# Second pass of the down product: four of z's seven sums loaded per unit instead of six, sums 6 and 7 made on VectorE

## What was changed

In units 9 to 15 only sums 4, 3, 2 and 5 are loaded. Sum 6 is made as sum 2 minus sum 1 over sum 2, and sum 7 as sum 5 minus sum 1 over sum 5. The four places go round from unit to unit: the next unit's sum 4 is loaded over sum 1, once sum 7 is made, sum 3 over sum 4, and sum 2 over sum 7. One semaphore counts the three sums that VectorE makes per unit. At the end of the kernel two loads on GpSimd's queue (`YL`, `XL01`) change places, and `XL01` moves.

```diff
 def z_slots():
...
-            else:
-                slot[n, m] = {3: 3, 5: 3, 2: 0, 7: 0, 1: 2, 6: 2, 4: 1}[m]
+        if n >= 9:
+            a, b, c, d = (slot[n - 1, 4], slot[n - 1, 3], slot[n - 1, 2], slot[n - 1, 1]) if n > 9 else (3, 0, 2, 1)
+            slot |= {(n, 3): a, (n, 5): a, (n, 7): a, (n, 2): b, (n, 6): b, (n, 1): c, (n, 4): d}
...
-          + [(n, m) for n in range(9, NDN) for m in (3, 4, 2, 5, 7, 6)])
+          + [(9, 3), (9, 4), (9, 2), (9, 5)]
+          + [(n, m) for n in range(10, NDN) for m in (4, 3, 2, 5)])
...
-        X01, XL01 = placed("X01", 1024, F32, 26624), placed("XL01", 1024, F32, 5632)
+        X01, XL01 = placed("X01", 1024, F32, 26624), placed("XL01", 1024, F32, 11264)
...
         def sync_z(e, n, m):
...
-            elif m in (3, 4, 2):
-                e.wait_ge(d_mm, dn_mm(n - 1, {3: 5, 4: 4, 2: 7}[m]))
+            elif m == 4:
+                e.wait_ge(sz_rdy, 3 * (n - 9))
+            elif m in (3, 2):
+                e.wait_ge(d_mm, dn_mm(n - 1, 4 if m == 3 else 7))
             else:
-                e.wait_ge(d_mm, dn_mm(n, {5: 3, 7: 2, 6: 1}[m]))
-                if m == 5:
-                    e.wait_ge(s1_rdy, n - 8)
+                e.wait_ge(d_mm, dn_mm(n, 3))
+                e.wait_ge(sz_rdy, 3 * (n - 9) + 1)
...
         def pool_program(e):
...
-                            e.wait_ge(d_mm, dn_mm(15, 5))
+                            e.wait_ge(sz_rdy, 3 * 7)
                             pool_xt(e, 15, 1)
...
                         e.wait_ge(d_mm, dn_mm(15, 4))
+                        e.dma_start(YL[:], y_d[rows(dn_tiles(15)[1]), 0:1024]).then_inc(yl_ld, 16)
+                        e.wait_ge(d_mm, dn_mm(15, 7))
                         pool_x01(e, 15)
-                        e.wait_ge(d_mm, dn_mm(15, 7))
-                        e.dma_start(YL[:], y_d[rows(dn_tiles(15)[1]), 0:1024]).then_inc(yl_ld, 16)
...
         def dve_unit_last(e, n):
...
             e.tensor_tensor(ZZ[ZSLOT[n, 1]][:], ZZ[ZSLOT[n, 3]][:], ZZ[ZSLOT[n, 4]][:], ALU.add
-                            ).then_inc(s1_rdy, 1)
+                            ).then_inc(sz_rdy, 1)
...
             e.tensor_tensor(CY[:], CX[:], dbank(n, 1), ALU.add).then_inc(e_t, 1)
+            e.wait_ge(sz_rdy, 3 * (n - 9) + 1)
+            e.tensor_tensor(ZZ[ZSLOT[n, 6]][:], ZZ[ZSLOT[n, 2]][:], ZZ[ZSLOT[n, 1]][:], ALU.subtract
+                            ).then_inc(sz_rdy, 1)
             e.wait_ge(e_t, n + 1)
             e.wait_ge(d_mm, dn_mm(n, 5))
             e.tensor_tensor(CX[:], CX[:], dbank(n, 5), ALU.subtract).then_inc(e_x, 1)
+            e.tensor_tensor(ZZ[ZSLOT[n, 7]][:], ZZ[ZSLOT[n, 5]][:], ZZ[ZSLOT[n, 1]][:], ALU.subtract
+                            ).then_inc(sz_rdy, 1)
...
         def pe_dprod(e, n, m):
-            if n >= 9 and m == 1:
-                e.wait_ge(s1_rdy, n - 8)
+            if n >= 9 and m in (1, 6, 7):
+                e.wait_ge(sz_rdy, 3 * (n - 9) + {1: 1, 6: 2, 7: 3}[m])
             else:
                 e.wait_ge(zz_ld[ZSLOT[n, m]], 16 * z_loaded(n, m))
```

More of the change, by code:

```diff
@@ L400, in build_program @@
         yb, y_w, y_w2 = sems("yb", 4), sems("y_w", 4), sems("y_w2", 4)
-        z9_ld, s1_rdy = sems("z9_ld", 2), sem("s1_rdy")
+        z9_ld, sz_rdy = sems("z9_ld", 2), sem("sz_rdy")
         y_ld, xt_ld, x01_ld, xl_ld = sems("y_ld", 4), sems("xt_ld", 2), sem("x01_ld"), sems("xl_ld", 2)
```

## The computation

```python
x = L0_attn_x                                    # [8, 2048, 2048] f32
x = x + _layernorm(attn(_layernorm(x), w_qkv, w_out))
gate = silu(_qlinear(h, wq_gate, s_gate))        # h = _layernorm(x), HID = 5632
up = _qlinear(h, wq_up, s_up)
x = x + _layernorm(_qlinear(gate * up, wq_down, s_down))   # the down product, to 2048 columns
# _qlinear: W = (wq - 128) * scale[:, None];  x @ W.T
```

## The kernel as it stood

| what | value |
|---|---|
| time, median of 3 (lowest, highest) | 2806.05 us (2805.97, 2811.42) |
| profiled execution: time, span of its slowest core (core 2) | 2805.28 us, 2803.8 us |
| spans of the eight cores | 2794.0 us (core 5) to 2803.8 us (core 2) |
| core 2, 2541 to 2779 us: DMA engines busy | 0.79 to 0.96 of each stretch of 33 to 35 us, 220 to 288 GB/s |
| core 2, the same stretches: VectorE busy | 14.0 to 18.7 us of 33 to 35 us |
| ZZ<-zs loads of 704 KB from 2510 us on | 41 on this core, median 7.4 us from issue to landing |
| TensorE's waits for z after 2498 us, core 2 | 0.89, 2.62, 1.86, 4.12, 0.43 us |
| the same, core 0 | 0.60, 2.43, 2.37, 2.12, 0.59 us |
| the same, core 1 | 0.78, 2.23 us |
| the same, core 5 | 0.87 us |

### One profiled run, no edit

The page is one execution under the profiler, slowest core; times in us unless marked ns, Lnnn a source line. Parts: engine busy times, 40 slices in busy tenths (PEclk is TensorE's granted clock), DMA queues, the critical chain, the costliest instruction groups (busy, mean ns, idle before and its releaser), DMA issues.

```text
span 2803.8 us, 41521 instructions; the slowest of 8 cores (2794.0 to 2803.8 us)
## 1 busy us (share of the span) xinstructions
PE 2696.4 (96%) x13798; PEld 1299.7 (46%) x14068; DVE 1562.2 (56%) x2690; ACT 1008.7 (36%) x1667; POOL 244.3 (9%) x361
## 2 busy tenths in 40 slices
PE   5999999999998999899999999999999999999996
PEld 3555555555554444444444444444444444444442
DVE  5444444444455567866666666666666842275444
ACT  3455555555555112333333323333333610062112
POOL 0100000000000000011111111110111100002122
PEclk9999999999999999999999999999999999999998
DMA  9542132131142445222222222222222666658987
GB/s 242 120 69 39 29 58 42 25 64 34 27 82 64 157 177 182 92 61 63 63 62 56 62 63 63 61 55 58 63 63 51 186 206 185 195 152 276 268 249 235
DMA packets 108638, 301.25 MB, mean 107 GB/s; under 512 B 44816, under 2 KB 45200, under 8 KB 102288
## 3 DMA queue, kind: packets, MB, share of 16 engines
q0 software_dynamic: 38352, 140.63, 21.0%
q1 hardware_dynamic: 70080, 157.94, 18.7%
HBM read 241.48 MB, written 90.70 MB: 118 GB/s over the span
## 4 chain that ended last, share of the span: by engine, by line
PE 90%; DMA 4%; DVE 2%; issue 2%; ACT 1%; POOL 0%; SPq 0%; DVEq 0%; ACTq 0%; POOLq 0%
PE ps L1666 37%; PE ps L1732 17%; PE ps L1563 15%; PE ps L1572 7%; PE ps L1645 6%; PE ps L1614 2%; PE ps L1625 2%; DMA ZZ<-zs 2%; DMA CF<-x 1%; PE ps L1601 1%; PE ps L1602 1%; PE ps L1657 1%; DMA YL<-ys 1%; PE ps L1546 0%; DVE STT L913 0%
## 5 line engine op out<-in xcount | busy, mean ns | idle before, releaser
L1666 PE MATMUL ps<-AT,WS 128*128 128x512 bf16 x2758 | 633.6, 379 | 7.3 <-DVE FX L992 1.8
L1732 PE MATMUL ps<-SL,ZZ 128*128 128x512 bf16 x2415 | 535.7, 381 | 17.3 <-DMA ZZ<-zs 11.2
L1666 PE MATMUL ps<-HD,WS 128*128 128x512 bf16 x2071 | 482.0, 379 | 5.2 <-DVE XO L904 3.0
L1563 PE MATMUL ps<-AT,WQK 128*128 128x512 bf16 x1980 | 452.5, 379 | 3.6
L1666 PEld LDWEIGHTS ps<-AT,WS 128*128 128x128 bf16 x2816 | 275.6, 98 | 338.3 <-issue 8.0
L1732 PEld LDWEIGHTS ps<-SL,ZZ 128*128 128x128 bf16 x2464 | 241.1, 98 | 311.7 <-issue 26.9
L1666 PEld LDWEIGHTS ps<-HD,WS 128*128 128x128 bf16 x2112 | 206.6, 98 | 252.6 <-issue 3.8
L1563 PEld LDWEIGHTS ps<-AT,WQK 128*128 128x128 bf16 x2048 | 197.6, 98 | 220.0 <-issue 1.4
L851 DVE TENSOR_REDUCE STT<-ps 128x1 f32<-128x640 f32 (+4 forms) x256 | 177.6, 735 | 194.2 <-PE ps L1602 134.3
L871 DVE COPY PT<-ps 128x1024 bf16<-128x1024 bf16 (+2 forms) x176 | 96.2, 577 | 247.6 <-PE ps L1614 247.5
L1572 PE MATMUL ps<-WV,AT 128*128 128x512 bf16 x996 | 226.8, 380 | 4.5 <-DMA WV<-wl 2.9
(11 more groups left out here) (152 smaller groups left out, 2731.6 us busy)
## 6 DMA issues: line engine op xcount, KB each, us to landing
ZZ<-zs SPq DMA_DIRECT2D x90, 704.0 KB, 6.0
zs<-ZS POOLq DMA_DIRECT2D x44, 640.0 KB, 5.6
WR<-wgu SPq DMA_DIRECT2D x44, 512.0 KB, 3.5
CF<-x SPq DMA_DIRECT2D x16, 1024.0 KB, 12.6
WQK<-wl POOLq DMA_DIRECT2D x32, 512.0 KB, 5.8
XO<-x SPq DMA_DIRECT2D x16, 1024.0 KB, 6.0
x1s<-XO POOLq DMA_DIRECT2D x16, 1024.0 KB, 4.2
zs<-ZB POOLq DMA_DIRECT2D x88, 128.0 KB, 2.4
```

Source lines behind the costliest of these rows:

```text
L1563: ins = e.matmul(o, w[:, k * P:(k + 1) * P], h1T(k, q * 512, 512), start=(k == 0), stop=(k == NKE - 1))
L1666: ins = e.matmul(bank(u, b), wset(n, w, k), moving(p, m, k), start=(k == 0 and m not in "547"), stop=(k == 7), skip_group_check=True)
L1732: return e.matmul(dbank(n, m), ZZ[ZSLOT[n, m]][:, k * P:(k + 1) * P], SL[k][:, s:s + 512], start=start, stop=stop, skip_group_check=True)
```

## Forecast, written ahead of the run

TensorE was taken as the bound; the gain ends near 9 us, less 2 us for remaining stops: 2796 to 2797 us of span, plus 1.5 us as time, 2798.5 us. Range: 2794 to 2805.5 us in 8 of 10 cases.

## Timing with the edit

New time over old: 0.9974, so close to no change.

The changed kernel takes 2801.99 us (median of 9 runs, lowest 2796.36), the kernel before 2806.05 us (median of 9, lowest 2804.97). The medians are of all runs; in some runs, of either kernel, one die ran at a lower clock, and the ratio leaves these out: 0.9974, 95% interval 0.9964 to 0.9984. On 2806.05 us that is 7.3 us less, 2798.8 us; 2798.5 us was forecast.

What follows compares the result with a forecast made beforehand.

Steps and rivals of the forecast that it cites:

- TensorE stops for z, and fewer loads remove most of that: Between units, before product 2: 1.4 MB less per unit removes most of core 2's 9.9 us of waits, not all.
- Sum 3's lead, shortened from three products to two, gives some back: In each changed unit: sum 3, issued right behind sum 4, counts against the gain; no separate size given.
- Two more operations on VectorE cost TensorE nothing: In each changed unit: two operations of 1.56 us each fit VectorE's idle 4.00 and 2.65 us; TensorE doesn't wait.
- The slowest core sets a floor near 2795 us of span, so the gain is about 7.5 us and not 12.3: Across cores: core 2 could gain 12.3 us, but core 5 still takes 2794.0 us, so gain ends near 9 us.
- 2 us for stops that remain: TensorE's stops left after the change: 2 us allowed, giving a span of 2796 to 2797 us.
- The end of the kernel counts as nothing: Kernel end: the two swapped loads count as nothing, as both are needed by the same operation.
- The strongest way to a slower time: Loads of sums 4, 3, 2 collide with layernorm traffic: 2 us more in six units, 2815 us; slower had 0.07.

## Review

### Why the prediction was right

In this part a stop is idle time of TensorE between its restart near 2500 us, when the weight's sums for the second pass are ready, and its last matmul; the tail is the time from that matmul to the end of the span.

The main cause of the gain: 1.4 MB less per unit on the DMA engines (0.90 busy before, 0.75 after, in the same 202 us), so that sum 2 of z, asked for two products ahead, mostly lands in time. With the old schedule kept and only these bytes left out, the kernel took 0.9979 of the time before (0.9966 to 0.9992) and TensorE's stops in the second pass fell from 5.84 to 1.42 us in the mean of the cores; the change itself takes 0.9974 and leaves 1.39 us. With the same 1.4 MB per unit taken from the residual's loads on GpSimd's queue, and all loads of z kept, the kernel took 0.9973.

- **TensorE stops for z, and fewer loads remove most of that.** Right. In units 10 to 15 the stops for sum 2, added over eight cores, went from 39.6 us to 0.6 us; with the old schedule and only the bytes left out, to 7.5 us.
- **Sum 3's lead, shortened from three products to two, gives some back.** Small, and its cause isn't shown: six of the stops left fall before product 3 of units 10 to 13, 2.7 us over eight cores, where the kernel before has none. But with the two new sums shrunk to two columns, which leaves that lead as it is, there is no stop before product 3, so the lead alone may not be what makes them. Most of what is left, 7.9 us over eight cores, is in unit 9 before product 2, whose loads the change leaves as they were (6.3 us before).
- **Two more operations on VectorE cost TensorE nothing.** Held as far as could be measured: no stop of TensorE is put down to VectorE. They took 1.62 us each where 1.56 was forecast, and the engine was still idle before its next waits. With both shrunk to two columns the kernel took 0.9965 of the time before (0.9950 to 0.9981), which doesn't tell it from the change; the stops in units 10 to 15 were 2.7 us over eight cores instead of 3.2 us.
- **The slowest core sets a floor near 2795 us of span, so the gain is about 7.5 us and not 12.3.** Near in the sum, 7.3 us measured, and the reasoning holds: before, the cores that restarted early (2497 to 2498.5 us) stopped for 7.7 to 9.9 us, and those that restarted late (2503 to 2504.7 us) for 0.9 to 4.3 us. The stops had hidden the late ones; with the stops gone these are the slowest. The mean span fell by 9.1 us, the slowest core's by 6.7 us.
- **2 us for stops that remain.** Too small for the core that counts. Core 4 kept 4.25 us of stops and 1.7 us of lower clock after the longest (granted clock 0.80 over 8.6 us), about 6 us in all.
- **The end of the kernel counts as nothing.** This step failed, though not for the exchange of the two last loads. That is worth nothing that shows, as forecast: with the old order put back the tail stayed at 24.62 us. But the tail fell from 27.15 to 24.44 us, as the last loads land sooner behind lighter traffic. With the old order at the end and only the bytes left out it was 24.65 us. The sum left this term out.

The two misses, 2.7 us forgotten in the tail and about 4 us too little for stops on the slowest core, have opposite signs. So it is partly luck that the total, 2798.5 us against 2798.8 us, came out closer than its parts.

The strongest way to a slower time was new stops for sum 3 on top of those for sum 2, 2 us more in each of six units, 2815 us. Twelve microseconds on the old 2806.05 us would be 2818 us, so that sum is 3 us short. Stops before product 3 did come, but at 2.7 us over all cores and units, and those for sum 2 went.

### What to carry to other kernels

Where an engine stops for the late one of many loads, price a saved load by the bytes it takes off the shared DMA engines, not by the queue it is in: 1.4 MB per unit taken from the residual's loads on another queue removed the stops as well as leaving out two loads of z (0.9973 and 0.9974). Lighter traffic also shortens what comes behind the loop; look at the last load's landing time before calling the tail unchanged. And when stops vary between cores, take the gain from the core that has few of them, as it becomes the slowest.

### What the runs showed of the hardware that was not expected

A copy from DRAM to DRAM weighs more than a load of the same size. With two copies of 704 KB per unit added to the changed kernel, the stops were 17.31 us in the mean of the cores and the tail 30.51 us; the kernel before, with two loads of that size in their place, had 5.84 and 27.15 us. Of the 17.31 us, about 4.5 us fall before product 3, whose sum the new schedule asks for later; the other 13 us are still more than twice 5.84.

Engines' busy share alone does not tell whether loads come late. With the x1 loads cut to rows of 1280 bytes the engines were busy 0.85 of the time at 246 GB/s, and the stops were 1.50 us; with whole rows and two loads of z less per unit they were busy 0.75 at 241 GB/s, and the stops were 1.39 us; the kernel before had 0.90 at 267 GB/s and 5.84 us.
